# Squares of a CIN layer: 32 rows moved into empty rows of another tile, the other 32 as one split fp32r pass of 96 rows per half chunk

**Profiler page.** How to read it: one execution, slowest core, us unless ns; L and a number is a source line. 1 busy time by engine, 2 the same in 40 slices (tenths; PEclk the granted TensorE clock), 3 DMA queues, 4 the chain that set the end, 5 groups by cost and what they waited for, 6 DMA issues and landing times.

```text
span 1665.7 us, 19523 instructions
## 1 busy us (share of the span) xinstructions
PE 1649.1 (99%) x7260; PEld 864.4 (52%) x7260; DVE 1574.2 (95%) x469; ACT 1031.0 (62%) x1104; POOL 1466.3 (88%) x631
## 2 busy tenths in 40 slices
PE   7999999999999999999999999999999999999998
PEld 3455545545555455455455554554555545545552
DVE  6999999999999999999999999999999999999977
ACT  2576666666665666656666656666566666566642
POOL 0599999999999999999999999999999999999974
PEclk9999999999999999999999999999999999999999
DMA  9776656776567675676765676656767656766433
GB/s 229 179 187 167 146 142 165 165 164 146 138 146 185 147 165 141 144 170 158 167 143 136 157 178 151 162 136 145 178 150 168 143 139 163 171 157 154 113 81 74
DMA packets 77663, 256.17 MB, mean 154 GB/s; under 512 B 14464, under 2 KB 15616, under 8 KB 77440
## 3 DMA queue, kind: packets, MB, share of 16 engines
q1 hardware_dynamic: 77424, 254.86, 64.4%
q10 hardware_dynamic: 144, 0.07, 0.0%
HBM read 136.91 MB, written 0.52 MB: 83 GB/s over the span
## 4 chain that ended last, share of the span: by engine, by line
PE 97%; POOL 1%; DVE 1%; ACT 0%; DMA 0%; issue 0%; SPq 0%
PE z L597 53%; PE z L568 27%; PE z L576 13%; PE z L535 2%; PE z L553 2%; POOL low L368 1%; DMA x_fine<-xT 0%; DVE pairs L430 0%; PE coarse_ps L525 0%; DVE pairs L448 0%; POOL pairs L382 0%; ACT h_base L686 0%; DVE pairs L435 0%; SPq L251 0%; ACT high L675 0%
## 5 line engine op out<-in xcount | busy, mean ns | idle before, releaser
L368 POOL TENSOR_TENSOR low<-pairs,high 128x1024 fp32r<-128x1024 f32 x488 | 1154.5, 2398 | 169.2 <-ACT high L675 168.1
L448 DVE TENSOR_TENSOR pairs<-x_fine,coarse_ps 128x3072 f32<-128x3072 f32 (+1 forms) x256 | 977.6, 3860 | 9.8 <-PE z L597 8.4
L597 PE MATMUL z<-pairs,w 128*64 128x512 f32 x4096 | 892.8, 594 | 0.7 <-POOL pairs L382 0.7
L675 ACT ACTIVATE high<-pairs 128x1024 fp32r<-128x1024 f32 x488 | 503.3, 1050 | 324.9 <-DVE pairs L430 214.5
L430 DVE TENSOR_TENSOR pairs<-x_fine,coarse_ps 128x4096 f32<-128x4096 f32 x124 | 547.8, 4419 | 54.7 <-PE z L576 53.6
L597 PEld LDWEIGHTS z<-pairs,w 128*64 128x64 f32 x4096 | 288.6, 137 | 572.0 <-issue 561.4
L568 PE MATMUL z<-high,w_hi 128*128 128x512 f32 x976 | 386.8, 396 | 1.3 <-ACT high L675 1.3
L568 PE MATMUL z<-high,w_lo 128*128 128x512 f32 x976 | 380.5, 390 | 0.0
L382 POOL TENSOR_TENSOR pairs<-x_fine,h_coarse 128x1024 f32<-128x1024 f32 x125 | 299.5, 2396 | 7.0 <-PE z L597 7.0
L667 ACT ACTIVATE coarse_ps<-h_coarse 128x1024 f32<-128x1024 f32 x217 | 220.5, 1016 | 87.6 <-DVE pairs L448 48.1
L576 PE MATMUL z<-low,w_hi 128*128 128x512 f32 x976 | 241.3, 389 | 0.8 <-POOL low L368 0.8
(11 more groups left out here) (28 smaller groups left out, 138.6 us busy)
## 6 DMA issues: line engine op xcount, KB each, us to landing
h_coarse<-h_base SPq DMA_DIRECT2D x434, 256.0 KB, 4.4
x_coarse<-xT SPq DMA_DIRECT2D x254, 256.0 KB, 5.5
x_fine<-xT SPq DMA_DIRECT2D x128, 256.0 KB, 7.6
x_fine<-xT SPq DMA_DIRECT2D x64, 512.0 KB, 6.7
pairs<-h_base SPq DMA_DIRECT2D x14, 256.0 KB, 5.0
pairs<-w1t SPq DMA_DIRECT2D x4, 512.0 KB, 10.0
w<-w2t SPq DMA_DIRECT2D x1, 1024.0 KB, 7.1
y<-y_sb SPq DMA_DIRECT2D x8, 64.0 KB
```

The costliest lines, as they stand in the source:

```text
L368: nc.gpsimd.tensor_tensor(low1[:, q % PAIRS1, a], pairs1[:, q % PAIRS1, a], high1[:, t % HIGHS].bitcast(fp32), ALU.subtract).then_inc(lo_m ...
L448: nc.vector.tensor_tensor(products2(g)[:, 0:n], x_fine[:, c % FINE, 0:n], spread(s, n), ALU.mult).then_inc(pairs_made, 1)
L597: mm = nc.tensor.matmul(z2[F * h:F * h + F, c % 2], w2[:, NA * b + a, :], products2(g)[:, a, h * HALF:(h + 1) * HALF], start=(b == 0 and a ...
L675: nc.scalar.activation(high1[:, t % HIGHS], pairs1[:, q % PAIRS1, a], ACT.Copy).then_inc(hi_made, 1)
```

**Old kernel.**

- time before, median of 3: 1668.3 us (1667.84 to 1669.17)
- the profiled execution's own time: 1667.54 us
- its span: 1665.7 us
- PE (TensorE matmul) busy: 1649.1 us, 99%
- DVE (VectorE) busy: 1574.2 us, 95%
- POOL (GpSimd) busy: 1466.3 us, 88%
- ACT (ScalarE) busy: 1031.0 us, 62%
- granted TensorE clock, mean: 0.999

**Task.**

```python
def _cin_layer(x0, hidden, W, b, n_fields, h_prev):
    Wr = W.reshape(W.shape[0], n_fields, h_prev)
    z = jnp.einsum('ofh,bef,beh->boe', Wr, x0, hidden) + b[:, None]
    return jax.nn.relu(z)
x0 = jnp.transpose(x, (0, 2, 1))
z1 = _cin_layer(x0, x0, W1, b1, F, F)
direct1, nxt = (z1[:, :H1, :], z1[:, H1:, :])
hidden1 = jnp.transpose(nxt, (0, 2, 1))
z2 = _cin_layer(x0, hidden1, W2, b2, F, H1)
y = jnp.sum(jnp.concatenate([direct1, z2], axis=1), axis=-1)
```

**Patch.** Of the 64 squares of each chunk, rows 32 to 63 are now made by ScalarE (`upper_square`) in place in rows 32 to 63 of the first tile of the last group of layer 1, which held products that the layer does not need; their weights come from the host in `w1t`, and they run through the split of that group. Rows 0 to 31 of chunks 2 to 31 are squared by ScalarE four times for each half chunk (`split_square`): once in fp32 and three times rounded to fp32r in rows 0 to 31, 32 to 63 and 64 to 95 of `squares`. GpSimd turns the first of these copies into the rest (`square_rests`), and TensorE adds each half by one fp32r matmul of 96 rows against `diag_r` (rounded, rest, rounded weights), one at the start of each step `k`. Chunks 0 and 1 keep plain fp32 matmuls, with 32 rows. The fp32 squares share the buffer `relus` with the reads of the sums, so the readers wait for one another. In the first steps ScalarE and VectorE make `diag_r` once (`split_diag`).

```diff
@@ sync: load_fine
-                    sp.wait_ge(squares_made, 2 * (c - FINE + 1))
+                    sp.wait_ge(squares_made, squares_count(c - FINE, 1))
+                    sp.wait_ge(upper_squares_made, c - FINE + 1)
@@ gpsimd
+            def square_rests(k):
+                n = k - 2 * FIRST_SQ
+                if n < 0 or 2 * k >= NQ:
+                    return
+                pool.wait_ge(squares_made, 2 * FIRST_SQ + n + 1)
+                nc.gpsimd.tensor_tensor(squares[0:SQ, :], whole_squares[0:SQ, :],
+                                        squares[0:SQ, :].bitcast(fp32),
+                                        ALU.subtract).then_inc(squares_lo_made, 1)
...
             for k in range(FIRST_K - 1, LAST_K + 2):
+                square_rests(k)
@@ tensor
             def squares1(c):
-                if c > 1:
-                    pe.wait_ge(direct_made, c)
-                    pe.wait_ge(hidden_made, 2 * c)
-                pe.wait_ge(squares_made, 2 * (c + 1))
-                for h in range(2):
-                    mm = nc.tensor.matmul(z1_of(c)[:, h, :], diag[F * h:F * h + F, :], squares[F * h:F * h + F, :],
-                                          start=True, stop=False)
-                mm.then_inc(squares_used, 1)
+                pe.wait_ge(squares_made, squares_count(c, 1))
+                for h in range(2):
+                    mm = nc.tensor.matmul(z1_of(c)[:, h, :], diag[SQ * h:SQ * h + SQ, :],
+                                          whole_squares[SQ * h:SQ * h + SQ, :], start=True, stop=False)
+                    mm.then_inc(squares_used, 1)
+
+            def split_squares1(c, h):
+                if h == 0:
+                    pe.wait_ge(direct_made, c)
+                    pe.wait_ge(hidden_made, 2 * c)
...
+                pe.wait_ge(squares_lo_made, 2 * (c - FIRST_SQ) + h + 1)
+                nc.tensor.matmul(z1[:, h, :], diag_r[0:3 * SQ, :], squares[0:3 * SQ, :],
+                                 start=(h == 0), stop=False).then_inc(squares_used, 1)
...
-                    if k % 2 == 0:
+                    if k >= 2 * FIRST_SQ:
+                        split_squares1(k // 2, k % 2)
+                    elif k % 2 == 0:
                         squares1(k // 2)
@@ scalar
+            def split_square(k):
+                c, h = k // 2, k % 2
+                if c >= NCH:
+                    return
+                act.wait_ge(fine_ready[c % FINE], fine_count(c))
+                act.wait_ge(reduced1, c - 1 + h)
+                if c > 2:
+                    act.wait_ge(reduced2, c - 2)
+                act.wait_ge(squares_used, squares_count(c, h) - 1)
+                x = x_fine[0:SQ, c % FINE, 0, h * HALF:(h + 1) * HALF]
+                nc.scalar.activation(whole_squares[0:SQ, :], x, ACT.Square)
+                for r in range(3):
+                    sq = nc.scalar.activation(squares[SQ * r:SQ * r + SQ, :], x, ACT.Square)
+                sq.then_inc(squares_made, 1)
+
+            def upper_square(q):
+                act.wait_ge(pairs_made, seq1(q) + 1)
+                nc.scalar.activation(products1(q)[SQ:F, 0], x_fine[SQ:F, (q // L1G) % FINE, 0],
+                                     ACT.Square).then_inc(upper_squares_made, 1)
...
@@ read_direct
+                if c == 0:
+                    act.wait_ge(squares_used, 2 * FIRST_SQ)
+                elif c < NCH - 1:
+                    act.wait_ge(squares_lo_made, 2 * (c + 1 - FIRST_SQ) + 1)
@@ read_z2
+                act.wait_ge(squares_lo_made, 2 * (min(c + 3, NCH) - FIRST_SQ))
@@ order of ScalarE in a step k
-                if k % 2 == 0 and u < NQ:
-                    square(k // 2)
...
+                if k % 2 == 1 and u < NQ:
+                    upper_square(v)
                 if u < NQ:
                     round_high(v, 0)
...
                 if u < NQ:
                     round_high(v, 2)
                 copy1(u + 2)
+                split_square(k + 1)
                 if u < NQ:
                     round_high(v, 3)
                 copy1(v + 2)
```

More of the change, by code:

```diff
@@ L35 @@
 GRP = 8
+SQ = F // 2
+FIRST_SQ = 2
 WHOLE = 6
@@ L128, in cin_program @@
         pairs2 = sb("pairs2", [P, PAIRS2, NA, CH])
-        squares = sb("squares", [P, HALF])
+        squares = sb("squares", [P, HALF], fp32r)
         w1_hi = sb("w1_hi", [P, L1G * NA, O1], fp32r)
@@ L132, in cin_program @@
         w2 = sb("w2", [P, L2G * NA, H2])
+        with nc.sbuf_tensor("diag_r", [P, O1], fp32r) as diag_r:
+            pass
         small_sb = sb("small_sb", [P, O1 + 2])
@@ L153, in cin_program @@
         shift16 = y_sb[0:F, 0:P]
+        whole_squares = relus
         first_fine = [sem(f"first_fine{a}") for a in range(NA)]
@@ L179, in cin_program @@
         squares_used = sem("squares_used")
+        squares_lo_made = sem("squares_lo_made")
+        upper_squares_made = sem("upper_squares_made")
+        diag_hi_made = sem("diag_hi_made")
+        diag_lo_made = sem("diag_lo_made")
         hidden_made = sem("hidden_made")
@@ L211, in xc_count, with squares_count @@
             return 32 * (q // XC + (q % XC == 0))
+        def squares_count(c, h):
+            return 2 * c + h + 1
         def hc_index(g):
@@ L402, in sum_weights @@
                 dve.wait_ge(w1_loaded[q], 16)
[L403 to L409, removed]
+                nc.vector.tensor_tensor(stage[:, q, 0], stage[:, q, 0], stage[:, q, 1],
                                         ALU.add).then_inc(w1_summed, 1)
@@ L492, in _ @@
             group1(5)
+            dve.wait_ge(diag_hi_made, 1)
+            nc.vector.tensor_tensor(diag_r[SQ:2 * SQ, :], diag[SQ:2 * SQ, :], y_sb[SQ:2 * SQ, 0:O1],
+                                    ALU.subtract).then_inc(diag_lo_made, 1)
             group2(0)
@@ L529, in squares1 @@
             def squares1(c):
-                if c > 1:
+                pe.wait_ge(squares_made, squares_count(c, 1))
[5 more added lines that the diff above has]
+                if h == 0:
                     pe.wait_ge(direct_made, c)
                     pe.wait_ge(hidden_made, 2 * c)
-                pe.wait_ge(squares_made, 2 * (c + 1))
-                for h in range(2):
-                    mm = nc.tensor.matmul(z1_of(c)[:, h, :], diag[F * h:F * h + F, :], squares[F * h:F * h + F, :],
-                                          start=True, stop=False)
-                mm.then_inc(squares_used, 1)
+                if c == FIRST_SQ and h == 0:
+                    pe.wait_ge(diag_hi_made, 3)
+                    pe.wait_ge(diag_lo_made, 1)
+                pe.wait_ge(squares_lo_made, 2 * (c - FIRST_SQ) + h + 1)
+                nc.tensor.matmul(z1[:, h, :], diag_r[0:3 * SQ, :], squares[0:3 * SQ, :],
+                                 start=(h == 0), stop=False).then_inc(squares_used, 1)
             def whole1(q):
                 c, k = q // L1G, q % L1G
-                pe.wait_ge(w1_summed, k + 1 + k // (L1G - 1))
+                pe.wait_ge(w1_summed, k + 1)
+                if q == L1G - 1:
+                    pe.wait_ge(upper_squares_made, 1)
                 for a in range(NA):
@@ L569, in group1 @@
                                                   high1[:, t % HIGHS, h * HALF:(h + 1) * HALF],
-                                                  start=False, stop=False)
+                                                  start=(q >= L1G * FIRST_SQ and k == 0 and a == 0 and h == 1
+                                                         and w is w1_hi), stop=False)
                     mm.then_inc(highs_used, 1)
@@ L632, in round_w1 @@
             def round_w1(q):
-                act.wait_ge(w1_summed, q + 1 + q // (L1G - 1))
+                act.wait_ge(w1_summed, q + 1)
                 nc.scalar.activation(w1_hi[:, q * NA:q * NA + NA], stage[:, q, 0], ACT.Copy).then_inc(w1_hi_made, 1)
@@ L640, in square, with split_diag @@
                     act.wait_ge(fine_ready[c % FINE], fine_count(c))
-                    act.wait_ge(squares_used, c)
+                    act.wait_ge(squares_used, 2 * c)
                 for h in range(2):
-                    nc.scalar.activation(squares[F * h:F * h + F, :],
-                                         x_fine[F * h:F * h + F, c % FINE, 0, h * HALF:(h + 1) * HALF],
+                    nc.scalar.activation(whole_squares[SQ * h:SQ * h + SQ, :],
+                                         x_fine[0:SQ, c % FINE, 0, h * HALF:(h + 1) * HALF],
                                          ACT.Square).then_inc(squares_made, 1)
+            def split_square(k):
[16 more added lines that the diff above has]
+                                     ACT.Square).then_inc(upper_squares_made, 1)
+            def split_diag():
+                act.wait_ge(squares_used, 2 * FIRST_SQ)
+                act.wait_ge(shifted, 1)
+                nc.scalar.activation(y_sb[SQ:2 * SQ, 0:O1].bitcast(fp32r), diag[SQ:2 * SQ, :],
+                                     ACT.Copy).then_inc(diag_hi_made, 1)
+                for r in (0, 2):
```

(15 more changed lines are left out.)

**Estimate beforehand.** TensorE was taken to set the time, busy throughout a chunk of 51.00 us. The forecast was 1668.3 us less 18 (0.60 for each of 30 chunks) plus 1 for first-chunk work: 1651 us, range 1645 to 1661.

**Outcome.** About level: a run takes 0.48% less time than it did.

The changed kernel takes 1659.4 us (median of 5 runs, 1659.04 to 1660.48), beside 1667.84 us (5 runs) for the kernel before: ratio 0.9952, 95% interval 0.9942 to 0.9963. That is 8.4 us faster, about half of the 17 us that the prediction forecast. The profiled span is 1657.4 us after, 1665.7 us before.

The account below looks back on a forecast made before the run.

Parts of the forecast that it names:

- The gain on TensorE: Chunks 2 to 31: four fp32 instructions (1.06 us) go, two fp32r matmuls (0.46 us) come, saving 0.60 us a chunk.
- The other engines fit: Within a chunk of about 50.4 us: GpSimd needs 49.6 us, VectorE 49.13, ScalarE about 38.
- the rival that the rest would cost the full 2.4 us: GpSimd would need 51.95 us a chunk and become the limit, about 1697 us; chance of slower 0.06.
- The first chunks "give back about 1 us": First-chunk work, splitting the diagonal weights and a later first upper square, costs about 1 us of the gain.
- a few microseconds in hand: ScalarE's last rounding of a step was taken to have this slack behind four squares of 2.5 us.

**Why the prediction was right on the steady steps and wrong on the sum.**

**The cause of the measured outcome.** The change makes each of 30 chunks 0.58 us shorter on TensorE (51.06 to 50.48 us), 17.4 us in all, and loses 9.1 us once, in the lead-in (the first 103 us), so that 8.4 us are left. Most of the loss comes from the place of one group of instructions on ScalarE: the first split square of chunk 2 (the squares of half a chunk, made four times) was put ahead of the rounding of the last product that chunk 1 needs in layer 1 (the last of group 7). It waits there until the load of chunk 2 lands at 80.0 us, and TensorE, which needs that rounding, stands still for 7.04 us (1.30 before). With those two swapped and nothing else changed, the kernel took 1653.3 us in place of 1659.4, and TensorE lost 2.8 us in the lead-in in place of 9.1. With only the square moved to that place in the kernel before the change, it took 1673.3 us in place of 1667.1.

**The gain on TensorE: right.** The forecast was that four fp32 instructions of 1.06 us together go and two fp32r matmuls of 0.23 us each come, 0.60 us for each chunk. Measured 0.58.

**The other engines fit: right, in the steady part.** The forecast had GpSimd at 49.6 us of a chunk of 50.4, on an estimate of 1.2 us for a rest of 32x512 (what rounding leaves over, subtracted on GpSimd). The rest took 1.27 us, and GpSimd was busy for 49.38 of 50.47 us. So the rival that the rest would cost the full 2.4 us, with 1697 us for the kernel, fell. ScalarE was forecast at about 38 us and shows 37.64.

**The first chunks "give back about 1 us": wrong, and this is the step that failed.** They gave back 9.1 us. That 1659.4 us still lies within the forecast's 1645 to 1661 is luck, since no term of its sum held a loss of this size. The parts, by TensorE's starts in both traces:

| where | before | after | lost |
|---|---|---|---|
| start of layer 1's group 6 | 66.21 | 68.08 | 1.9 |
| wait for the last rounding of group 7 | 1.30 | 7.04 | 5.7 |
| from the restart to the step's matmuls of layer 2 | 4.04 | 5.42 | 1.4 |

The prediction said that the four squares of 2.5 us stand ahead of the last rounding of a step, and took that rounding to have a few microseconds in hand. In the steady part it has 1.5 us in hand with the squares ahead of it (in one step it ends at 816.54 us and TensorE takes it up at 818.05), which is enough, and of the 60 split squares only the first waited for a load. In the lead-in the chunk's load lands at 80.0 us, later than the rounding is needed, and the split square waits for all four tiles of it although it reads only the first. The transfers that hold the first tile had landed by 65.7 us; a wait for these alone was not tried. The squares are 2.4 us of the delay; the 3.18 us that ScalarE stands idle ahead of them are the wait for the load, and it was not priced. A rounding whose product was ready at 68.1 us stood still behind a square whose load was not there until 80.0. The Trainium skill, PSUM — Partial Sum Buffer, section "Engine vs sequencer instructions", says that the queues of ScalarE, VectorE and GpSimdE are strictly first in, first out. The trace agrees, with that rounding, which ran only at 82.47 us.

**The clock took its part.** Over the window 76.5 to 83.5 us with almost no matmul, TensorE's granted clock averaged 0.68, and from 83.5 to 89.0 us it was 0.50, that is 1.2 GHz. Eight matmuls took 3.62 us there and 1.98 at the upper level of 2.4 GHz. The stretch from the restart to layer 2 took 2.2 us longer at the lower level; the table has 1.4 of them, since the kernel before waited 0.8 us for GpSimd there. With the two instructions swapped, the idle time was 1.29 us and the clock stayed at 1.00; with the early place alone, TensorE waited 5.86 us and the clock was 0.52 behind it. The Trainium skill, Advanced Engine Details and Errata, section "Clock Domains", says that the array's clock is gated to 1.2 GHz when idle. The 0.50 here agrees.

**The first 1.9 us.** The direct rows of chunk 0 (the outputs of layer 1 that are summed as they are) are read 1.24 us later, since they go into the buffer that now holds the fp32 squares of chunk 1 until TensorE has used them. ScalarE, before and then after:

```profile
43.43 1.37 ACT L697 ACTIVATE relus<-z,small_sb 64x512 f32<-64x512 f32 x2 [2.89 <-PE z L553]
```

```profile
44.67 1.38 ACT L780 ACTIVATE relus<-z,small_sb 64x512 f32<-64x512 f32 x2 [3.72 <-PE z L562]
```

The splitting of the diagonal weights ahead of the first product of layer 2 accounts for about 0.65 us of the rest (that product starts at 50.06 us, its input was ready at 49.4). With both moved out of the way as well as the swap, the kernel took 1653.55 us, no less than with the swap alone: TensorE gained 1.3 us and then waited 1.01 us for VectorE. That the moved subtraction on VectorE is what held it, by the 1.26 us that it took, is read from the trace and was not tried by itself. So what the 1.9 us are worth in the time is not shown: taking their causes away in this way gave nothing back.

**What to carry to other kernels.**

Price a change of order for the first pass through a loop by itself: a place that has slack in the steady part may stand, in the lead-in, behind a load that has not landed, and on an engine that works its queue in order, as ScalarE did here, it holds back all that follows. Weigh a one-time wait against the gain of each step: the 9.1 us lost here are the gain of some 31 steps of 0.29 us. And where TensorE stands still for several microseconds, look at the granted clock of the stretch behind it, since the restart may be slow as well: 0.50 behind 7.04 us, 0.52 behind 5.86, 1.00 behind 1.29.

**What the hardware showed that was not expected.**

A subtraction of 32x128 on VectorE with both inputs in SBUF took 0.28 us while GpSimd was idle (at 49.7 us), and 1.26 us when it started at 78.68 us in the middle of GpSimd's subtractions; it ended at 79.94 us, 0.14 us after the one that GpSimd was working on (67.96 + 11.84 = 79.80). The Trainium skill, SBUF — State Buffer, section "Who interferes with whom", says that a VectorE operation on two tensors in SBUF contends with GpSimd's reads. The 1.26 us agree, in one sighting; that the subtraction waited for GpSimd is read from the times, and no run tried it. The products of this kernel read one operand from PSUM and keep their 4.42 us while GpSimd is busy.
